# A fifth slot for attention probabilities, feed-forward buffers laid into idle parts of the weight buffers, a reordered start, and newly drawn priority lists

## The chip, the cores and the metric

The kernel runs on one core of a Trainium2 chip. The metric is the time of one execution in microseconds (us) of device time. Engines are named as in the profile: PE (matrix products; PEld is its weight load), DVE (vector), ACT (activation functions), POOL (GpSimd) and SP, which here only issues DMA transfers; ACT issues transfers too.

## What is computed

The reference is one transformer layer over 2048 tokens of width 128, in fp32:

```python
x = x + _layernorm(_L0_attn_ref(_layernorm(x), ...))
x = x + _layernorm(_L0_ffn_ref(_layernorm(x), ...))

def _L0_attn_ref(hidden, ...):                 # H=16 heads of 8, 4 key heads
    x = hidden
    x = x + global_latent_attn(rmsnorm(x, norm1_w), ...)   # causal over all 2048 tokens
    x = x + local_gqa_attn(rmsnorm(x, norm2_w), ...)       # window of 32 tokens
    return x                                   # both: rope, qk_norm, softmax(q k^T / sqrt(8)) v, wo

def _L0_ffn_ref(x, ...):
    h = layernorm(x) * ln_gamma + ln_beta
    sw1, sw2, ew1, ew2 = map(_bit_quant, ...)  # weights to -1, 0, +1 times a scale per row
    shared_out = silu(h @ sw1.T) @ sw2.T
    # 8 experts, the top one for each token, scaled by its softmax probability
    return shared_out + routed_out
```

## The kernel before

The tokens are handled in eight blocks of 256 (`BLOCKS`, b = 0 to 7). For each block the kernel runs the global attention (a = G), the local attention (a = L) and the feed-forward. The steps of one block and attention are: `stat` and `norm` (the statistics and the normalised rows, on DVE with POOL taking the roots), `xT` and `proj` (turn and project on PE; rope, squares and sums on DVE), three Newton steps for the query and key norms (POOL; for the first block of G and the last of L on DVE, `root`), `split` (DVE writes each query as two fp16 halves into `qe`) and `ksplit` (POOL does it for keys into `ke`), then a DMA transpose of each on SP (`qT`, `kT`), or, in the two blocks named in `TURNED`, a turn on PE with copies on ACT.

Attention goes by units: four heads of one key group against one or two key tiles. A unit is two halves of Q·K on PE into a pair of PSUM banks each (at most three of the four pairs hold scores), one exp per half on ACT into a slot of `prob` in SBUF, for diagonal tiles a mask on POOL, and P·V on PE (the product with the values). A unit's exp needs its slot, number n modulo `NP`, to be free, that is, the P·V of unit n - `NP` done. Then follow `oevac`, `oT`, `onT` and `wo` (scale by the row sum, turn, output projection). The weights of the feed-forward are turned into ternary values by DVE once, in the first hundred microseconds (`prep`, `limits`, 18 `ternary` steps, `bound`, `scales`). When only the last chain is left, PE runs filler products (`fill`, line 1226) in its gaps.

The order of the work on every engine is fixed when the program is built: `make_plan` walks the steps with a table of assumed durations, and takes on each engine the ready step with the highest urgency, which is its distance to the end plus a number from the table `PULL` (one number for each class of step and block); `KNOBS` holds a few more such numbers. Each engine then runs its list strictly in order and waits at semaphores. The loads of inputs stand at the start of the lists of SP and ACT.

Of the kernel before, what the change touches and what calls it, by code (L numbers as in the profile page):

```python
# [16 lines left out]
P = 128  # L17
# [45 lines left out]
NP = 4  # L63
# [6 lines left out]
LANDED = 20.2  # L70
# [8 lines left out]
def count(b):  # L79
    return BLOCKS[b][1]  # L80
# [47 lines left out]
class Steps:  # L128
# [24 lines left out]
    def weights(self):  # L153
        op = self.op
        op((PE, "weights"), 2.0, earliest=7.45)
        op((DVE, "weights"), 2.1, earliest=7.45)
        op((POOL, "weights"), 3.7)
        op((ACT_E, "weights"), 13.2)
        for k, t in enumerate((0.35, *[0.95] * 6, 1.8)):
            op((DVE, "prep", k), t, (DVE, "prep", k - 1) if k else (DVE, "weights"), earliest=LANDED)  # L160
# [10 lines left out]
    def front(self, a, b):  # L171
        op, p, g = self.op, b - 1, a == G
        old = lambda *k: [k] if b else []
        op((DVE, "stat", a, b), (0.69, 0.4), (DVE, "weights") if g else (DVE, "wo", G, b), *old(DVE, "norm", a, p),
           earliest=(9.5 if b else 7.0) if g else 0)
# [28 lines left out]
        op((DVE, "split", a, b), (2.95 + 0.8 * crowded, 1.6 + 0.4 * crowded), (POOL, "proj", a, b), *queries_read)  # L204
# [3 lines left out]
    def attend(self, a, b):  # L208
        op, p, g = self.op, b - 1, a == G
        for u in [(a, b, *u) for u in units_of(a, b)]:  # L210
# [8 lines left out]
            op(("Q", *u), whole, *([(ACT_E, "qturn", a, b), (ACT_E, "kturn", a, b)] if (a, b) in TURNED else [(SP, "qT", a, b), (SP, "kT", a, b)]), earliest=0 if g else LANDED)  # L219
# [7 lines left out]
    def close(self, a, b):  # L227
# [7 lines left out]
        op((PE, "wo", a, b), (0.53, 0.27), (ACT_E, "onT", a, b), earliest=LANDED, bank=[((DVE, "wo", a, b), 0)])  # L235
# [11 lines left out]
    def feed(self, b):  # L247
# [5 lines left out]
        op((DVE, "fparts", b), (0.7, 0.45), (ACT_E, "fhT", b), *([(DVE, "fout", p, count(p) - 1)] if b else []))  # L253
# [71 lines left out]
CLASS = {"weights": "weights", "prep": "weights", "bound": "weights", "ternary": "weights", "wturn": "weights", "scales": "weights",  # L325
# [1481 lines left out]
```

## Time and profile before

| | |
|---|---|
| median of three runs | 471.88 us (470.68 to 472.49) |
| the profiled execution's own time | 471.06 us |
| its span, first to last instruction | 469.3 us, mean granted TensorE clock 0.989 |
| PE busy | 419.9 us (89% of the span) |
| ACT busy | 346.5 us (74%) |
| DVE busy | 337.2 us (72%) |
| POOL busy | 190.1 us (41%) |

A busy time is the sum of an engine's instruction spans with overlaps counted once. Shares over the whole span mix stages that are held up by different things, so the stretches have to be read apart. About 243 of the PE instructions at the end are the fillers, which count as busy.

### The profile page before, as it was taken

To read this page: it belongs to the slowest core of one execution; us is meant where nothing else is said; L and a number is where in the kernel's file an instruction comes from. 1 tells how busy PE (TensorE), PEld (TensorE's weight loads), DVE (VectorE), ACT (ScalarE), POOL (GpSimd) and SP (SyncE) were. 2 spreads that over 40 slices of the span, in tenths; PEclk is the share of its full clock that TensorE was granted. 3 is DMA by queue.
4 is the path that set the end of the run, shared out by engine and by line. 5 is a ranking of instruction groups with operands and counts; after the bars stand their busy time and mean duration, and the time that the engine had idled before them with its cause. 6 is when DMAs were issued, how large, how long until landed. Compare 5 with 4: busy or idle time off the path is not lost.

```text
span 469.3 us, 15823 instructions
## 1 busy us (share of the span) xinstructions
PE 419.9 (89%) x6319; PEld 231.9 (49%) x6319; DVE 337.2 (72%) x964; ACT 346.5 (74%) x478; POOL 190.1 (41%) x454
## 2 busy tenths in 40 slices
PE   0356998889999999999999999999999999999998
PEld 0233444534455454455445555454454554755675
DVE  1699999974675868476584866676886787886465
ACT  0153789779999999988999998899787887326012
POOL 3279878664672457553152631221241021021101
PEclk9999799989999999999999999999999999999999
DMA  7604206340022003222020020000020000000000
GB/s 199 176 1 47 47 2 98 46 90 11 2 46 48 1 15 48 48 48 46 3 47 14 3 47 3 7 8 1 10 36 17 15 1 8 8 1 14 2 1 11
DMA packets 43272, 14.98 MB, mean 32 GB/s; under 512 B 36280, under 2 KB 42432, under 8 KB 43200
## 3 DMA queue, kind: packets, MB, share of 16 engines
q1 hardware_dynamic: 39776, 11.05, 13.4%
q10 hardware_dynamic: 3424, 2.92, 2.2%
q8 instruction: 51, 0.84, 0.8%
q14 instruction: 21, 0.17, 0.1%
HBM read 4.39 MB, written 1.05 MB: 12 GB/s over the span
## 4 chain that ended last, share of the span: by engine, by line
PE 54%; ACT 13%; DVE 12%; issue 10%; POOL 6%; DMA 3%; SPq 2%; ACTq 0%; DVEq 0%; POOLq 0%
PE psum L1246 18%; ACT prob L1039 12%; PE psum L1217 9%; PE psum L1226 6%; PE psum L1353 5%; PE psum L1342 5%; PE psum L1211 2%; PE psum L1153 1%; PE psum L1277 1%; PE psum L1312 1%; DMA qT<-qe_g 1%; DMA qT<-qe_l 1%; DMA rw<-in_L_ffn_router_w_dram 1%; PE psum L1259 1%; PE psum L1267 1%
## 5 line engine op out<-in xcount | busy, mean ns | idle before, releaser
L1039 ACT ACTIVATE prob<-psum 128x1024 f32<-128x1024 f32 (+3 forms) x352 | 303.1, 943 | 49.9 <-PE psum L1217 48.4
L1246 PE MATMUL psum<-prob,V 128*32 128x256 f32 (+3 forms) x3040 | 171.2, 352 | 5.9 <-POOL prob L955 4.2
L1246 PEld LDWEIGHTS psum<-prob,V 128*32 128x32 f32 x3040 | 78.4, 111 | 62.8 <-issue 25.3
L1217 PE MATMUL psum<-qT,kT 32*128 32x256 f16 (+3 forms) x1520 | 82.4, 256 | 15.0 <-ACT prob L1039 11.2
L1217 PEld LDWEIGHTS psum<-qT,kT 32*128 32x128 f16 x1520 | 29.2, 92 | 74.4 <-ACT prob L1039 42.8
L955 POOL TENSOR_SCALAR_AFFINE_SELECT prob<-prob 128x512 f32<-128x512 f32 x64 | 43.1, 690 | 26.9 <-ACT prob L1039 26.2
L973 POOL TENSOR_SCALAR frs<-fmv 128x1 f32<-128x1 f32 x16 | 3.4, 215 | 89.4 <-DVE fmv L1747 89.4
L1226 PE MATMUL psum<-band,identb 128*128 128x320 bf16 x243 | 36.0, 299 | 0.0
L1353 PE MATMUL psum<-t2T,h1p 128*128 128x512 f16 x128 | 30.3, 380 | 1.1 <-ACT prob L1039 0.8
L1342 PE MATMUL psum<-early,t1T 128*128 128x256 f16 x256 | 30.0, 273 | 0.0
L1226 PEld LDWEIGHTS psum<-band,identb 128*128 128x128 bf16 x243 | 23.3, 98 | 9.0 <-issue 0.6
L1342 PEld LDWEIGHTS psum<-early,t1T 128*128 128x128 f16 x256 | 24.3, 98 | 4.7 <-issue 2.0
L1728 DVE TENSOR_TENSOR early<-psum,oh 128x512 f32<-128x512 f32 x27 | 18.2, 684 | 10.6 <-PE psum L1353 10.6
L1687 DVE TENSOR_TENSOR early<-hp,psum 128x2048 f16<-128x2048 f16 x16 | 19.0, 1216 | 1.4 <-PE psum L1312 1.1
L1353 PEld LDWEIGHTS psum<-t2T,h1p 128*128 128x128 f16 x128 | 11.5, 97 | 15.5 <-issue 3.0
L1211 PE MATMUL psum<-band,identb 32*32 32x320 bf16 (+1 forms) x512 | 12.8, 302 | 2.7 <-ACT prob L1039 1.8
L1716 DVE SCALAR_TENSOR_TENSOR early<-early 128x512 f32<-128x512 f32 x8 | 5.5, 690 | 12.2 <-ACT early L1084 12.2
L1592 DVE TENSOR_TENSOR qe_g<-sinp_g,qe_g 128x256 f16<-128x256 f32 x16 | 14.0, 912 | 0.3
L885 POOL TENSOR_SCALAR frs<-fmv 128x2 f32<-128x2 f32 x8 | 1.5, 192 | 30.9 <-DVE fmv L1619 30.8
L1592 DVE TENSOR_TENSOR qe_l<-sinp_l,qe_l 128x256 f16<-128x256 f32 x16 | 13.6, 888 | 0.3
L1732 DVE TENSOR_TENSOR early<-early 128x512 f32<-128x512 f32 x16 | 11.3, 704 | 2.7 <-ACT early L1091 1.4
L1084 ACT ACTIVATE early<-early,tscale 128x512 f32<-128x512 f32 x8 | 5.8, 723 | 9.5 <-DVE early L1695 9.5
(239 smaller groups left out, 635.8 us busy)
## 6 DMA issues: line engine op xcount, KB each, us to landing
X<-in_L_attn_hidden_dram SPq DMA_DIRECT2D x8, 128.0 KB, 6.9
early<-in_L_ffn_expert_w_dram ACTq DMA_DIRECT2D x1, 1024.0 KB, 7.0
out_dram<-X SPq DMA_DIRECT2D x16, 64.0 KB, 1.5
band<-in_band_dram ACTq DMA_DIRECT2D x1, 320.0 KB, 3.8
rope<-in_rope_dram SPq DMA_DIRECT2D x1, 256.0 KB, 3.6
early<-in_L_ffn_shared_w_dram ACTq DMA_DIRECT2D x2, 128.0 KB, 9.7
qT<-qe_l SPq DMA_TRANSPOSE x14, 3.0
kT<-ke_g SPq DMA_TRANSPOSE x7, 4.0
```

Of the source, the lines that this page charges most:

```text
L955: pool.affine_select(out=d, in_=d, compare_op=ALU.is_ge, fill=0.0, base=0, pattern=[[0, 2], [0, 2], [1, P]], channel_multiplier=-1).then_i ...
L1039: act.activation(d, src, ACT.Exp, scale=float(HD) ** -0.5 * QSCALE ** -2).then_inc(exp_done, 1)
L1211: pe.matmul(psum[32 * k:32 * k + 32, at[m] + lo:at[m] + hi], identb[rows, rows], band[rows, k, lo:hi], start=True, stop=False, tile_positi ...
L1217: ins = pe.matmul(psum[:, at[m] + c:at[m] + c + w], kT[a][rows, t % kept[a], g, :], query_rows(a, b, g, rows, q, w), start=(a == G and k = ...
L1226: pe.matmul(psum[:, 512 * i:512 * i + 2 * P + 2 * WIN], identb[:], band[:, 0, :], start=True, stop=True, skip_group_check=True)
L1246: ins = pe.matmul(o[32 * m:32 * m + 32, at + q:at + q + w], V[a][:, t % kept[a], V_AT[g]:V_AT[g] + 32], prob[:, n % NP, m, c:c + w], start ...
L1342: ins = pe.matmul(bank(s)[:, 0:w], t1T[:, FT * e + f, :], hm[:, e, p, 0:w], start=(e == 0 and p == 0), stop=(e == NE - 1 and p == 1))
L1353: ins = pe.matmul(bank(s, j)[:], h1p[:, p, FT + f, P * i:P * i + P], t2T[:, 4 * j:4 * j + 4, f, :], start=(p == 0 and f == 0), stop=(p == ...
L1592: ins = dve.tensor_tensor(qe[a][:, i, :, 2:4, :], whole[:, i].unsqueeze(2).broadcast_to([P, H, 2, HD]), qe[a][:, i, :, 0:2, :], ALU.subtract)
L1687: dve.tensor_tensor(hm[:, :, :, P * i:P * i + P], h.unsqueeze(1).broadcast_to([P, NE, 2, P]), m.unsqueeze(2).broadcast_to([P, NE, 2, P]), ...
L1728: dve.tensor_tensor(sel[:, i, 4 * j:4 * j + 4, :], bank(s, j)[:].rearrange("p (e d) -> p e d", e=4), oh[:, i, 0, 4 * j:4 * j + 4].unsqueez ...
L1732: link(dve.tensor_tensor(sel[:, i, 0:4, :], sel[:, i, 0:4, :], sel[:, i, 4:8, :], ALU.add))
```

## The change

1. `NP` goes from 4 to 5: `prob` has a fifth slot. Room for it comes from `hp`, `fo`, `s1s` and `h1p`, which lose buffers of their own and become views of the unused ends of `early` and `early2` (the buffers of raw and ternary weights); `fparts` now has to come after the last ternary step.
2. The loads are dealt out anew. ACT issues only the six small ones that G's projection needs, and then one exp of a small constant. SP issues all others, 24 of them, x block by block among them and the four big feed-forward loads last. The semaphores are split to match (`ident_in`, `rope_in`, `wl_in`, `wf_in`).
3. DVE's first work is broken up into `casts`, `latent` and `weights`, so that statistics of block 0 no longer have to follow all of it.
4. `split` makes one cast and one subtraction of 256 columns into a new small buffer `qd`, and then two fp16 copies, 512 columns each, that spread the halves into `qe`; before it cast and subtracted already spread, in two pieces each.
5. The planner's table of durations follows, and `KNOBS` and `PULL` are drawn anew, which moves work everywhere between the start and the last 67 us.

```diff
-NP = 4
+NP = 5
...
-KNOBS = {"half1": 1215, "half0": 7208, "whole": 0.37, "look": 0.04, "merge": -1e+09, "stay": -1334}
+KNOBS = {"half1": -1232, "half0": 8427, "whole": 0.43, "look": 0.03, "merge": -1, "stay": 0}
...
-    "pvg": (-1040, -10582.6, -2949.7, -4356.5, -3052.2, -10217.1, -9838.6, -19794),
+    "pvg": (-12716.2, -7324, -30.6, -11072.4, 61.4, -9965.7, -7368.6, -18588.3),
...
-        hp = sb("hp", [P, 2, QB], F16)
+        hp = early[:, NE * QB + 2 * NE * P:NE * QB + 2 * NE * P + QB].bitcast(F16).rearrange("p (k q) -> p k q", k=2)
...
-        s1s = sb("s1s", [P, FT, QB])
...
-        h1p = sb("h1p", [P, 2, 2 * FT, QB], F16)
+        spare = early2[:, 6 * FT * QB:]
+        s1s = spare[:, 0:FT * QB].rearrange("p (f q) -> p f q", q=QB)
+        h1p = spare[:, FT * QB:].bitcast(F16).rearrange("p (k f q) -> p k f q", k=2, q=QB)
...
         def _(sp):
             sp.dma_start(X[:, tiles(0), :], x_v[:, tiles(0), :]).then_inc(x_in[0], 16)
-            sp.dma_start(ident[:], ident_d).then_inc(small_in, 16)
-            sp.dma_start(rope[:], rope_d).then_inc(small_in, 16)
-            sp.dma_start(wraw[G][:, 0:P], g_wq).then_inc(wa_in, 16)
...
+            sp.dma_start(ident[:], ident_d).then_inc(ident_in, 16)
+            sp.dma_start(rope[:], rope_d).then_inc(rope_in, 16)
+            sp.dma_start(X[:, tiles(1), :], x_v[:, tiles(1), :]).then_inc(x_in[1], 16)
+            sp.dma_start(wraw[L][:, 0:P], l_wq).then_inc(wl_in, 16)
...
+            for b in range(4, NB):
+                sp.dma_start(X[:, tiles(b), :], x_v[:, tiles(b), :]).then_inc(x_in[b], 16)
+            sp.dma_start(w1n[:, 0:NE * FT, :], ew1.rearrange("e (t p) d -> p (e t) d", p=P)).then_inc(wf_in, 16)
...
         def _(act):
             def weights():
-                act.dma_start(wraw[L][:, 0:P], l_wq).then_inc(wf_in, 16)
...
+                act.dma_start(kvd[:], g_kv_down).then_inc(wa_in, 16)
...
+                act.dma_start(rw[:], router_w).then_inc(wa_in, 16)
+                act.wait_ge(const_ready, 1)
+                act.activation(first_exp[:], mhalf[:, 0:1], ACT.Exp)
...
-                dve.wait_ge(small_in, 32)
                 dve.wait_ge(wa_in, 16 * 6)
-                dve.tensor_copy(identb[:], ident[:]).then_inc(prep_read, 1)
-                dve.tensor_copy(identh[:], ident[:]).then_inc(prep_read, 1)
-                wait_full(dve, s, 0)
-                dve.tensor_copy(kvdT[:], bank(s, 0)[0:32, 0:P]).then_inc(free(s, 0), 1)
...
-                for i in range(n):
-                    ins = dve.tensor_copy(qe[a][:, i, :, 0:2, :], whole[:, i].unsqueeze(2).broadcast_to([P, H, 2, HD]))
-                link(ins)
-                for i in range(n):
-                    ins = dve.tensor_tensor(qe[a][:, i, :, 2:4, :], whole[:, i].unsqueeze(2).broadcast_to([P, H, 2, HD]),
-                                            qe[a][:, i, :, 0:2, :], ALU.subtract)
+                hi, lo = [qd[a][:, k, 0:n] for k in range(2)]
+                link(dve.tensor_copy(hi, qn[a][:, 0:n, 0:P]))
+                link(dve.tensor_tensor(lo, qn[a][:, 0:n, 0:P], hi, ALU.subtract))
+                for k, half in enumerate((hi, lo)):
+                    ins = dve.tensor_copy(qe[a][:, 0:n, :, 2 * k:2 * k + 2, :].rearrange("p i h t d -> p (i h) t d"),
+                                          half.rearrange("p i (h d) -> p (i h) d", d=HD).unsqueeze(2).broadcast_to([P, n * H, 2, HD]))
                 ins.then_inc(part_ready[a], 1)
```

The first place is the start of DVE's list. `ident`, `wqkv_g` and `rwT` are weights and constants; `X` to `stats_g` are the statistics of a block, `Hn` and `xn_g` its normalised rows, and `cosp_g` opens the work behind the projection. Before:

```order
L1388 CAST identb<-ident 128x128
L1389 CAST identh<-ident 128x128
L1391 COPY kvdT<-psum 32x128
L1393 TENSOR_SCALAR wqkv_g<-wraw_g,nw_g 128x128
L1395 TENSOR_SCALAR wqkv_g<-psum,nw_g 128x64
L1399 COPY rwT<-psum 128x8
L1510 BN_STATS stats_g<-X 128x6 x2
L1513 BN_AGGR mv_g<-stats_g 128x2 x2
L1525 TENSOR_SCALAR Hn<-X,mv_g,rs_g 128x128
L1527 TENSOR_SCALAR xn_g<-X,mv_g,rs_g 128x128
```

Here the statistics follow six rows of work on weights. The same place now, from the first row on:

```order
L1531 BN_STATS stats_g<-X 128x6 x2
L1534 BN_AGGR mv_g<-stats_g 128x2 x2
L1401 CAST identb<-ident 128x128
L1402 CAST identh<-ident 128x128
L1546 TENSOR_SCALAR Hn<-X,mv_g,rs_g 128x128
L1548 TENSOR_SCALAR xn_g<-X,mv_g,rs_g 128x128
L1546 TENSOR_SCALAR Hn<-X,mv_g,rs_g 128x128
L1548 TENSOR_SCALAR xn_g<-X,mv_g,rs_g 128x128
L1407 COPY kvdT<-psum 32x128
L1531 BN_STATS stats_g<-X 128x6 x2
L1534 BN_AGGR mv_g<-stats_g 128x2 x2
L1412 TENSOR_SCALAR wqkv_g<-wraw_g,nw_g 128x128
```

The statistics of block 0 have moved from behind the weights to the front, and the weights stand behind the statistics of block 1. Further on (not shown) the normalisation of block 1 and the statistics of block 2 stand ahead of the first row with `cosp_g`; before only the normalisation of block 1 did.

The second place is ACT's list up to its first copy for the projection (`xT_g`). Before, the end of its fourteen loads:

```order
L993 DMA gb<-in_L_ffn_ln_beta_dram 128x1
L994 DMA early<-in_L_ffn_expert_w_dram 128x16x128
L995 DMA early<-in_L_ffn_shared_w_dram 128x2x128
L996 DMA early<-in_L_ffn_expert_w_dram 128x8x256
L997 DMA early<-in_L_ffn_shared_w_dram 128x256
L1004 ACT_TABLE_LOAD
L1004 COPY xT_g<-psum 128x256 x2
```

The table load stands behind the big loads. And now, whole:

```order
L1003 DMA kvd<-in_L_attn_g_kv_down_dram 128x32
L1004 DMA kvup<-in_L_attn_g_k_up_dram 32x32
L1005 DMA kvup<-in_L_attn_g_v_up_dram 32x32
L1006 DMA wraw_g<-in_L_attn_g_wq_dram 128x128
L1007 DMA nw_g<-in_L_attn_norm_w_dram 128x1
L1008 DMA rw<-in_L_ffn_router_w_dram 8x128
L1010 ACT_TABLE_LOAD
L1010 ACTIVATE first_exp<-mhalf 128x1
L1017 COPY xT_g<-psum 128x256 x2
```

The four big loads (`early`) have left ACT's list, and the table load stands ahead of any wait for data of the projection.

The third place is DVE's list from the first `split` to the projection work of block 1 (`sinp_g` holds the scaled queries, `qd_g` and `qe_g` the halves). Before:

```order
L1587 TENSOR_TENSOR sinp_g<-qk_g,ny_g 128x2x128
L1589 CAST qe_g<-sinp_g 128x16x16 x2
L1592 TENSOR_TENSOR qe_g<-sinp_g,qe_g 128x16x16 x2
L1510 BN_STATS stats_g<-X 128x6 x2
L1513 BN_AGGR mv_g<-stats_g 128x2 x2
L1549 TENSOR_TENSOR cosp_g<-psum,rope 128x320
```

Four of these rows read or write halves spread over the heads. Now:

```order
L1610 TENSOR_TENSOR sinp_g<-qk_g,ny_g 128x2x128
L1612 CAST qd_g<-sinp_g 128x256
L1613 TENSOR_TENSOR qd_g<-sinp_g,qd_g 128x256
L1615 COPY qe_g<-qd_g 128x32x16 x2
L1546 TENSOR_SCALAR Hn<-X,mv_g,rs_g 128x128
L1548 TENSOR_SCALAR xn_g<-X,mv_g,rs_g 128x128
L1546 TENSOR_SCALAR Hn<-X,mv_g,rs_g 128x128
L1548 TENSOR_SCALAR xn_g<-X,mv_g,rs_g 128x128
L1572 TENSOR_TENSOR cosp_g<-psum,rope 128x320
```

One subtraction has gone, the copies are new, and the four rows of block 2's normalisation have taken the place of block 2's statistics ahead of block 1's projection work.

## Rows read from the trace of the kernel before

**Rows 1.** Busy time by stretch: us; each engine's busy us (instructions); granted clock; DMA share, GB/s

```profile
0.00:29.60 29.60, 7.62 (x36) 5.21 (x36) 15.12 (x56) 4.25 (x8) 11.62 (x25) 1.00 0.55 149
...
43.50:110.00 66.50, 59.01 (x881) 29.08 (x881) 58.20 (x186) 55.87 (x74) 48.94 (x112) 0.92 0.32 51
110.00:402.10 292.10, 279.84 (x4662) 148.81 (x4662) 204.50 (x565) 260.34 (x342) 108.25 (x271) 1.00 0.11 21
402.10:469.30 67.20, 64.67 (x664) 44.30 (x659) 46.14 (x131) 19.98 (x47) 9.24 (x20) 1.00 0.02 5
```

**Rows 2.** Timeline, 0 to 36 us: start, us, engine, line, operation, [idle before <-releaser]

```profile
8.58 0.23 DVE L1388 CAST identb<-ident 128x128 bf16<-128x128 f32 x1 [8.58 <-DMA rw<-in_L_ffn_router_w_dram]
...
10.69 0.47 DVE L1510 BATCH_NORM_STATS2 stats_g<-X 128x6 f32<-128x128 f32 x2
...
13.55 0.35 DVE L1525 TENSOR_SCALAR Hn<-X,mv_g,rs_g 128x128 f32<-128x128 f32 x1 [2.10 <-POOL rs_g L899]
14.77 0.48 DVE L1510 BATCH_NORM_STATS2 stats_g<-X 128x6 f32<-128x128 f32 x2
...
18.56 0.49 DVE L1549 TENSOR_TENSOR cosp_g<-psum,rope 128x320 f32<-128x320 f32 x1
...
23.79 0.42 DVE L1587 TENSOR_TENSOR sinp_g<-qk_g,ny_g 128x256 f32<-128x256 f32 x1
...
24.78 2.00 DVE L1592 TENSOR_TENSOR qe_g<-sinp_g,qe_g 128x256 f16<-128x256 f32 x2
...
27.37 0.46 DVE L1549 TENSOR_TENSOR cosp_g<-psum,rope 128x320 f32<-128x320 f32 x1
...
29.59 0.82 PE L1217 MATMUL psum<-qT,kT 32*128 32x256 f16 x12 [0.86 <-ACT kT L1012]
```

**Rows 3.** Line L812, the load of x for block 0, in the view by line

```profile
DMA to landing us min/median/max: 3.2/3.2/3.2
```

**Rows 4.** Line L822, the loads of x for blocks 1 to 7

```profile
L822 SPq DMA_DIRECT2D X<-in_L_attn_hidden_dram x7: 402/471/864, 5.1 to 8.5; - x7
...
DMA to landing us min/median/max: 4.0/8.5/9.1
```

**Rows 5.** Chain that ended last, 28 to 105 us: start, us, what

```profile
36.45 1.21 POOL ke_g L942
37.67 1.35 SPq L836
39.07 4.36 DMA qT<-qe_g
43.47 0.40 PE psum L1217 x8
```

**Rows 6.** Form of single lines on DVE: ns min/median/max, first and last start

```profile
L1589 DVE CAST qe_g<-sinp_g x16: 279/293/718, 24.2 to 200.3; 128x256 f16<-128x256 f32 x16
...
L1592 DVE TENSOR_TENSOR qe_g<-sinp_g,qe_g x16: 417/714/1376, 24.8 to 201.2; 128x256 f16<-128x256 f32 x16
```

**Rows 7.** Groups by line and shape on DVE: busy us, mean ns, idle before

```profile
L1718 DVE CAST h1p<-early 128x512 f16<-128x512 f32 x8 | 3.9, 482 | 0.3
```

**Rows 8.** Timeline of ACT, block 2's first exp and block 3's

```profile
62.63 1.73 ACT L1039 ACTIVATE prob<-psum 128x768 f32<-128x768 f32 x2 [0.52 <-PE psum L1217]
...
89.22 1.94 ACT L1039 ACTIVATE prob<-psum 128x1024 f32<-128x1024 f32 x2 [0.69 <-PE psum L1217]
```

**Rows 9.** Timeline of DVE, 68 to 88 us

```profile
68.36 0.34 DVE L1602 RECIPROCAL rec_g<-psum 128x32 f32<-128x32 f32 x1
...
81.89 0.15 DVE L1447 COPY top<-psum 128x2 f32<-128x2 f32 x1
...
87.44 0.48 DVE L1549 TENSOR_TENSOR cosp_g<-psum,rope 128x320 f32<-128x320 f32 x1
```

**Rows 10.** Waits: engine, line, what it waited for: us in total, times, longest

```profile
PE psum L1246 <- POOL prob L955: 4.2, 3, 3.1
```

**Rows 11.** Timeline of DVE and PE, 418 to 424 us

```profile
418.69 0.42 DVE L1587 TENSOR_TENSOR sinp_l<-qk_l,ny_l 128x256 f32<-128x256 f32 x1
...
421.75 0.62 PE L1175 MATMUL psum<-identh,qe_l 128*128 128x128 f16 x8 [0.50 <-DVE qe_l L1592]
```

More of the change, by code:

```diff
@@ L154, in weights @@
         op = self.op
[L155 to L158, printed above, removed]
+        op((DVE, "casts"), 0.5, earliest=4.6)
+        op((PE, "latent"), 0.45, earliest=LANDED_G)
+        op((DVE, "latent"), 0.3, (PE, "latent"))
+        op((PE, "weights"), 0.9, (DVE, "latent"))
+        op((DVE, "weights"), 0.75, (PE, "weights"), (DVE, "casts"))
+        op((POOL, "weights"), 4.5)
+        op((ACT_E, "weights"), 5.3)
         for k, t in enumerate((0.35, *[0.95] * 6, 1.8)):
-            op((DVE, "prep", k), t, (DVE, "prep", k - 1) if k else (DVE, "weights"), earliest=LANDED)
+            op((DVE, "prep", k), t, (DVE, "prep", k - 1) if k else (DVE, "weights"), earliest=LANDED if k else LANDED_L)
         for i, (t, off) in enumerate(((0.95, -0.3), (3.4, -2.6))):
@@ L322, in levels @@
     return level
-CLASS = {"weights": "weights", "prep": "weights", "bound": "weights", "ternary": "weights", "wturn": "weights", "scales": "weights",
+CLASS = {"weights": "weights", "prep": "weights", "bound": "weights", "casts": "weights", "latent": "weights", "ternary": "weights", "wturn": "weights", "scales": "weights",
          "stat": "front", "norm": "front", "xT": "front", "proj": "front", "ksplit": "front", "split": "front", "kT": "front",
@@ L418, in make_plan @@
     ready, ended = dict(steps.earliest), {}
-    waiting, order, free = [[] for _ in range(5)], [[] for _ in range(5)], [0.0] * 4 + [9.0]
+    waiting, order, free = [[] for _ in range(5)], [[] for _ in range(5)], [0.0] * 4 + [18.0]
     queues = [[("Q", a, b, *u) for b in range(NB) for u in units_of(a, b)] for a in (G, L)]
@@ L670, in build @@
         qe = two("qe", [P, 2, H, 4, HD], F16)
+        qd = two("qd", [P, 2, 2, P], F16)
         ke = two("ke", [P, 2, KVH, 4 * 2, 2, HD], F16)
@@ L1753, in fout @@
                 dve.tensor_tensor(X1[:, t, :], X1[:, t, :], fl[:], ALU.add).then_inc(y_ready, 1)
-            run = {"weights": weights, "prep": prep, "bound": bound, "ternary": ternary, "scales": scales,
+            run = {"casts": casts, "latent": latent, "weights": weights, "prep": prep, "bound": bound, "ternary": ternary, "scales": scales,
                    "stat": stat, "norm": norm, "proj": proj, "root": root, "split": split,
```

115 lines of the change are left out of this document (65 added, 50 removed).

## The prediction

> **What bounds the kernel now.** I read the table of stretches first [rows 1]. From 110 to 402 us PE is busy 279.8 of 292.1 us at full clock, ACT 260.3 and DVE 204.5: this stretch is PE's, and 12.3 us without PE work is all that a better order can win there, unless it takes work away, which nothing here does. The tail from 402 us looks as full, but its PE time contains the fillers; it is a chain. The first 110 us are the other place: PE works 7.6 of the first 29.6 us, and up to 110 us the clock averages 0.92.
>
> The timeline of the start [rows 2] then says what is late. DVE does nothing until 8.58, when the last small weight has landed. Weights come first, the statistics of block 0 only at 10.69. They take 0.76 (POOL's roots, 2.10, end at 13.55), the normalised rows 1.2 (to 14.77). DVE next does block 1's statistics and rows, and reads block 0's projection only at 18.56. The squares, sums and roots take 5.2 (to 23.79), `split` 3.0 (last subtractions 24.78 + 2.00), the turns through PE and ACT 2.8, and the first scores begin at 29.59. All that follows to block 3 waits, block by block, on such a chain: for block 1 the chain of work that ended last runs through POOL's key split (36.45 + 1.21), SP's key transpose at 37.67, the query transpose at 39.07 that lands 4.36 later, and Q·K at 43.47 [rows 5].
>
> **The head, part 2 and 3.** x of block 0 lands 3.2 after its issue [rows 3], so near 4.0 (an estimate: the issue put in the first microsecond). From statistics to normalised rows is 14.77 - 10.69 = 4.1, so rows at 8.1. Behind them, in the new order, DVE has `kvdT` (0.3, estimate from the 0.23 cast of the same size [rows 2]), block 1's statistics 0.8, POOL's roots 2.1 (the weights fit into this wait), block 1's rows 1.2 and block 2's statistics 0.8: 13.3, against 18.56, so 5.3 earlier. That wants x of block 1 by 8.4 and of block 2 by 12.5. Their loads took 4.0 at the least and 8.5 in the median [rows 4]; issued as fourth and ninth on SP, with the median they come near 10.8 and 13.2 (estimate), and the projection is read at about 15.7: 2.9 earlier. The six small loads that PE and DVE need stand alone on ACT now; before they were among nine that had landed by 8.58, which I take as the bound (+0.3 at most, since the roots' wait hides it). I take 5.3: the low end needs the loads that come first on an emptier queue to be as slow as those of blocks 4 to 7 before.
>
> The moved loads cost nothing on their own queues: SP's 24 issues take until about 19 us (estimate from 1.35 and less for one), and its first transpose, needed at 37.67 - 5.8, waits for POOL. ACT sheds eight issues. The big weights, which land last, are wanted by DVE's `prep` in a gap of at least a microsecond; without that cover 1 us.
>
> **Split, part 4.** Before: one product 0.42, two casts of 0.29 to 0.72, two subtractions of 0.42 to 1.38 [rows 6]. New: 0.42, one cast (0.29), one subtraction (0.42), two spreading copies of 512 columns. No such copy runs before; the nearest row is the cast of 512 columns in `h1p`, 0.48 [rows 7]. Sum 2.1, bounds 1.7 (copies at the cast's 0.29) and 3.0 (copies at 0.93 each, if they are held up like the subtractions). First scores: 13.3 + 5.2 + 2.1 + 2.8 = 23.4, that is 6.2 earlier. The subtraction's spread of 0.42 to 1.38 arises beside POOL's key split. The Trainium skill's "SBUF — State Buffer" says under "Who interferes with whom" that such DVE operations lock a port pair shared with GpSimd, the second to issue blocking fully; by it split and key split would run after each other and scores begin at about 24.6 (estimate), the sum being 1 us worse. In the rows of before they overlap, so I go by these.
>
> Behind the split DVE now has block 2's four rows (1.2) where it had its statistics (0.6), so block 1's projection is read at 13.3 + 5.2 + 2.1 + 1.2 = 21.8 instead of 27.37: 5.6 earlier, and block 1's Q·K starts near 37.9 instead of 43.47. Block 2's first exp goes from 62.63 [rows 8] to about 57.0.
>
> **Where part of it is lost.** Block 3's first exp stood at 89.22 [rows 8]. Before, DVE did its query split ahead of the work on the bounds, 81.89 to 87.44 [rows 9], 5.5 long; in the new list this work stands ahead of the split, beginning when the output turn of 68.36 has gone to about 62. The split then ends at 79 to 80.5 rather than near 81.9, and the queries land 4 us later, at 83.6 or so. ACT's work up to block 3 took 62.63 to about 88.5, 25.9 us, so it is free at 57.0 + 25.9 = 82.9. Both meet: first exp near 84.0, **5.2 earlier**. Bounds: 2.5 (the x loads late) and 6.2 (nothing lost).
>
> **The fifth slot and the new order, parts 1 and 5.** The slot lets an exp run one unit further ahead of P·V, and so PE defer P·V while the next scores are made. ACT and PE do the same exps and products. What can come back is idle time of PE between 110 and 402 us: 12.3 us at most [rows 1]. Counted over PE's order, before 37 of 176 units begin their scores with three units unread (the limit, as four slots allow), now 17 begin with four. So the slot is used, but for a tenth of the units; I take a quarter of the idle time, **3 us**, bounds 0 and 6. The views of buffers cost nothing by themselves: `fparts` now follows the last ternary step, but both stand in DVE's list, the ternary steps ahead of block 0's `fparts` as before, so no wait between engines is added.
>
> **The tail.** From the product of the router of block 6 on, PE's order is the same row for row. There the local split of block 7 runs from 418.69 and PE waits for it, 0.50, to 421.75 [rows 11]. 3.0 becomes 2.1: **0.9 earlier** (0 to 1.3).
>
> **Sum.** -5.2 - 3 - 0.9 = -9.1, against the profiled execution's own 471.06 (span 469.3 and 1.8 outside it, itself 0.8 below the median): 462.0.
>
> **Rivals.** (a) More: the order gets most of PE's idle time back, 6 to 8 us of 12.3, and the head its 6.2: 455 to 459. For it: ACT is only 89% busy there. Against it: the idle time is spread in many short waits, and an order fixed ahead always leaves some.
> (b) Less: x loads late (-2.5), the slot gives 0 to 2: 465.5 to 469.4. For it: the median of 8.5 us [rows 4]; against: those loads queued behind others that have now moved. The Trainium skill's "DMA: Bandwidth & Descriptors" says under "Issuing engines are not separate DMA queues" that loads of SP and ACT share the same engines, which would make this the likelier; the share of 0.55 over the first 29.6 us [rows 1] shows no full queue on the average.
> (c) No change: DVE's bound work ahead of block 3's split costs its whole 5.5, and the slot is never what an exp waits for; what the head won is spent waiting. 471.06 less 0 to 0.9: 470.2 to 471.
> (d) Slower: an order that sends PE to P·V of masked units early. A diagonal unit's P·V waits for POOL's mask, and POOL also carries Newton steps and key splits; before, this cost 4.2 us in three waits [rows 10]. With four units outstanding instead of three the masks come in denser groups; if each of the 16 global diagonal units of blocks 4 to 7 made PE wait 0.7 us, +11, the sum would be 471.06 - 5.2 - 0.9 + 11 = 476. It decides from 8.5 us of such waits on, as the other terms are then eaten. Against it: the extra slot is just what allows P·V to be put off.
>
> **How the numbers follow.** Forecast (459 to 465.5): 0.50; (a) 0.14; (b) 0.20; (c) 0.10; (d) 0.06. Half a per cent, 2.4 us, is about what a measurement of this kernel can tell from no change; forecast, (a) and (b) are all faster by more, 0.84; same 0.10; slower 0.06. The range leaves out half of (a), most of (c) and (d): 455.5 to 469.4.
>
> **What would show it.** Right: statistics of block 0 near 4, projection read near 13.3, first scores near 23.4, block 1's Q·K near 38, block 3's first exp near 84; `split` 2.1 us; PE's idle time in the middle stretch 9 us instead of 12.3; the tail shorter by 0.9 and no more. Wrong: POOL's masks among PE's long waits; DVE's projection of block 0 held by a load of x; an exp of block 3 that waits for queries after 86; copies in `split` of over 0.9 us; a middle stretch whose PE idle time stays at 12.

## The result, and the profile after

The changed kernel takes 467.18 us (median of ten, 465.93 to 469.76) against 471.32 in the same comparison: a ratio of 0.9924, 95% interval 0.9901 to 0.9947. (Ratios here are of means; the intervals behind them are all 95%.) It is faster, by less than 1%: 4.1 us in medians, 3.6 in means, and not the 9.1 forecast. The start gave as much as was forecast of it; the new order with the fifth slot, which was to add 3 us, took some of it back. One execution of e4 below (495.5 us) is over 1.5% above the fastest of its kernel, counts as slow and is left out of that kernel's median and ratio.

The start, in the timeline of the changed kernel (start, us, engine, line, operation, idle before and what ended it), beside [rows 2, 5]:

```profile
3.17 0.48 DVE L1531 BATCH_NORM_STATS2 stats_g<-X 128x6 f32<-128x128 f32 x2 [3.17 <-DMA X<-in_L_attn_hidden_dram]
...
6.26 0.37 PE L1121 MATMUL psum<-ident,kvd 128*32 128x128 f32 x1 [6.26 <-DMA rw<-in_L_ffn_router_w_dram]
6.66 0.35 DVE L1546 TENSOR_SCALAR Hn<-X,mv_g,rs_g 128x128 f32<-128x128 f32 x1 [2.17 <-POOL rs_g L918]
...
12.55 0.46 DVE L1572 TENSOR_TENSOR cosp_g<-psum,rope 128x320 f32<-128x320 f32 x1
...
17.75 0.42 DVE L1610 TENSOR_TENSOR sinp_g<-qk_g,ny_g 128x256 f32<-128x256 f32 x1
...
23.48 0.87 PE L1232 MATMUL psum<-qT,kT 32*128 32x256 f16 x16 [0.44 <-ACT kT L1025]
...
37.80 0.92 PE L1232 MATMUL psum<-qT,kT 32*128 32x256 f16 x12
...
87.34 0.35 PE L1232 MATMUL psum<-qT,kT 32*128 32x256 f16 x8 [1.89 <-DMA kT<-ke_g]
```

The projection is read at 12.55 instead of 18.56, the first scores start at 23.48 instead of 29.59, block 1's at 37.80 instead of 43.47. Block 3's start at 87.34. The row of 89.22 in [rows 8], which the prediction took for block 3's first exp, is one of block 2's last; block 3's first scores stood at 93.21 before, and its first exp, a diagonal one of 768 columns, at 93.59, so they come 5.9 earlier.

By stretch (us; busy us of PE, PEld, DVE, ACT, POOL with instructions; granted clock; DMA share, GB/s), beside [rows 1]:

```profile
0.00:29.60 29.60, 12.47 (x70) 7.70 (x70) 21.86 (x70) 10.14 (x17) 15.62 (x41) 1.00 0.54 149
...
110.00:402.10 292.10, 277.61 (x4584) 149.93 (x4582) 202.88 (x559) 254.66 (x332) 105.79 (x263) 0.98 0.13 21
402.10:467.50 65.40, 62.68 (x638) 42.79 (x637) 44.81 (x128) 19.40 (x46) 9.12 (x20) 1.00 0.02 6
```

PE has 4.9 us more work behind it at 29.6 us. From 110 us on it is idle longer, 292.1 - 277.6 = 14.5 us where it was 12.3, and its clock, 1.00 before, is 0.98. The same view in steps of 2 us shows where:

```profile
230.00:232.00 2.00, 1.56 (x42) 1.12 (x44) 1.02 (x4) 2.00 (x5) 0.00 (x0) 0.98 0.11 30
232.00:234.00 2.00, 2.00 (x44) 0.75 (x36) 0.84 (x6) 1.14 (x3) 0.00 (x0) 0.50 0.04 8
234.00:236.00 2.00, 2.00 (x25) 1.47 (x24) 0.89 (x4) 1.99 (x3) 0.00 (x0) 0.66 0.00 0
...
324.00:326.00 2.00, 0.95 (x18) 0.52 (x18) 1.93 (x7) 1.40 (x2) 0.31 (x1) 1.00 0.00 0
...
328.00:330.00 2.00, 2.00 (x30) 0.87 (x30) 1.81 (x8) 1.67 (x3) 0.00 (x0) 0.50 0.13 37
330.00:332.00 2.00, 2.00 (x54) 0.64 (x48) 0.52 (x4) 0.30 (x1) 0.00 (x0) 0.50 0.00 0
332.00:334.00 2.00, 2.00 (x56) 0.99 (x52) 0.00 (x0) 1.37 (x4) 0.00 (x0) 0.50 0.04 8
334.00:336.00 2.00, 2.00 (x42) 1.56 (x34) 1.05 (x4) 1.03 (x2) 0.00 (x0) 0.92 0.00 0
```

Twice the clock falls from 2.4 to 1.2 GHz (0.50), for about 3.4 and 6.8 us, both times where PE is at local scores (blocks 3 and 5) and has stood still for a part of the microseconds before. The second time it had waited 1.05 us for a row of block 4's feed-forward. At the half level PE did up to 5.1 us less work: (0.04 + 1.00 + 0.68) + (0.24 + 3 x 1.00 + 0.16), the shortfall of the clock times 2 us over the steps from 230 to 236 and from 326 to 336, of which one (326 to 328, at 0.88) is not shown. The time at the half level is twice this shortfall.

The profiled execution took 469.2 us. The sixteen executions of the changed kernel (ten here, six of the first experiment) fall into two groups by mean granted clock: ten with 0.989 or more took 465.3 to 467.3 us (mean 466.5), six with 0.985 or less 468.9 to 469.8 (mean 469.4). Two of the sixteen were traced, both of the lower group and both with these two falls. A mean does not say where a clock fell: that the upper group is without falls in the middle is inferred, not shown.

### The profile page after: what moved, and what is told of

Same layout as the page of the kernel before. It is cut to its first block, busy times and chain, and to the rows that moved or that the text cites. A ratio compares the mean times of both kernels' runs of the same rounds, so it can differ in the third digit from the quotient of the medians.

```text
span 467.5 us, 15826 instructions
## 1 busy us (share of the span) xinstructions
PE 420.0 (90%) x6320; PEld 234.3 (50%) x6320; DVE 337.8 (72%) x964; ACT 347.2 (74%) x478; POOL 188.8 (40%) x454
## 3 DMA queue, kind: packets, MB, share of 16 engines
HBM read 4.39 MB, written 1.05 MB: 12 GB/s over the span
## 4 chain that ended last, share of the span: by engine, by line
PE 52%; DVE 17%; ACT 11%; issue 9%; POOL 4%; DMA 1%; SPq 0%; ACTq 0%; DVEq 0%; POOLq 0%
PE psum L1261 17%; ACT prob L1052 10%; PE psum L1232 9%; PE psum L1241 6%; PE psum L1357 5%; PE psum L1368 4%; PE psum L1226 2%; DVE early L1505 2%; PE psum L1327 2%; PE psum L1168 1%; DVE early L1501 1%; PE psum L1292 1%; PE psum L1274 1%; DMA kT<-ke_g 1%; PE psum L1309 1%
## 5 line engine op out<-in xcount | busy, mean ns | idle before, releaser
L1261 PEld LDWEIGHTS psum<-prob,V 128*32 128x32 f32 x3040 | 80.5, 112 | 67.1 <-issue 26.1
L1232 PE MATMUL psum<-qT,kT 32*128 32x256 f16 (+3 forms) x1520 | 78.5, 261 | 16.8 <-ACT prob L1052 12.1
L1368 PE MATMUL psum<-t2T,early 128*128 128x512 f16 x128 | 30.3, 380 | 0.1
L1710 DVE TENSOR_TENSOR early<-early,psum 128x2048 f16<-128x2048 f16 x16 | 19.0, 1217 | 3.9 <-PE psum L1327 3.6
L1368 PEld LDWEIGHTS psum<-t2T,early 128*128 128x128 f16 x128 | 11.6, 98 | 14.1 <-issue 1.7
L1226 PE MATMUL psum<-band,identb 32*32 32x320 bf16 (+1 forms) x512 | 15.0, 319 | 1.9 <-ACT prob L1052 0.8
L945 POOL TENSOR_SCALAR nv_l<-ss_l 128x40 f32<-128x40 f32 x7 | 1.6, 223 | 34.5 <-DVE ss_l L1586 34.5
L1634 DVE TENSOR_TENSOR X<-psum,X 128x256 f32<-128x256 f32 x8 | 3.4, 424 | 16.2 <-PE psum L1292 16.2
L1718 DVE TENSOR_TENSOR early<-psum,early 128x256 f32<-128x256 f32 x16 | 6.6, 417 | 8.0 <-PE psum L1357 7.9
L1226 PEld LDWEIGHTS psum<-band,identb 32*32 32x32 bf16 x512 | 5.7, 88 | 13.0 <-ACT prob L1052 7.2
```

Of the source, the lines that this page charges most:

```text
L1226: pe.matmul(psum[32 * k:32 * k + 32, at[m] + lo:at[m] + hi], identb[rows, rows], band[rows, k, lo:hi], start=True, stop=False, tile_positi ...
L1232: ins = pe.matmul(psum[:, at[m] + c:at[m] + c + w], kT[a][rows, t % kept[a], g, :], query_rows(a, b, g, rows, q, w), start=(a == G and k = ...
L1261: ins = pe.matmul(o[32 * m:32 * m + 32, at + q:at + q + w], V[a][:, t % kept[a], V_AT[g]:V_AT[g] + 32], prob[:, n % NP, m, c:c + w], start ...
L1368: ins = pe.matmul(bank(s, j)[:], h1p[:, p, FT + f, P * i:P * i + P], t2T[:, 4 * j:4 * j + 4, f, :], start=(p == 0 and f == 0), stop=(p == ...
L1710: dve.tensor_tensor(hm[:, :, :, P * i:P * i + P], h.unsqueeze(1).broadcast_to([P, NE, 2, P]), m.unsqueeze(2).broadcast_to([P, NE, 2, P]), ...
```

## The experiments

Two theories stood at the start. **A**: the middle loses by its clock. **B**: the middle loses by its order, through PE's waits, whatever the clock does. A third, **C**, was that an earlier start is spent waiting in any order. To keep orders apart from the rest, some kernels follow a given order instead of choosing by urgency. In the edits, `...` stands for rows left out, and words in square brackets for a list too long to print:

```diff
+FORCED = [[('latent',),('xT',0,0),('weights',),('proj',0,0), ...], ...]
...
+                options[e] = [o for o in options[e] if o[2][0] != "qk" and entry(o) == nxt]
```

**The changed kernel again** (e1_again, no edit).

> The changed kernel once more, unchanged. Theory A (what the start won is lost in the middle because the granted clock falls twice between 110 and 402 us, at 232 and at 328 us in the profiled execution, 9 us at the half level in which PE does some 4.6 us less work): executions with a mean clock of 0.989 or more take 464.5 to 466 us by span, those at 0.985 or below about 467.5, and the falls come at the same local attention units. Theory B (the middle loses to longer idle time of PE, 14.5 instead of 12.3 us, whatever the clock): no relation of time and mean clock, and PE idle again 14 to 15 us between 110 and 402 us.

466.88 us, 0.9919 (0.9888 to 0.9951). The profiled execution, 469.75 us, has the falls at the same two places; the fastest, at a mean clock of 0.996, takes 465.26. So time goes with the clock, as A says; but the execution at 0.996 is still 3.3 us above the forecast, and PE's idle time in the profiled one was 14.7 us, as B says. This execution also tells falls apart by place. Like the first profiled one it spent 10.2 us at the half level in the middle; in the first 110 us it spent 20.5 against 3.4 (summed as above from the 2 us steps). It took only 0.55 us longer. So, as far as one pair of executions shows, 17 us more of half clock in the first 110, part of it while PE stood idle, cost little.

**The start alone** (e2_head_only): the changed kernel's loads and list starts, from there the order of before, four slots, the old `split`.

```diff
+FORCED = [the changed kernel's lists up to block 1's projection (DVE), block 2's xT (PE, ACT), block 0's ksplit (POOL), then those of before]
+SLOTS = 4    # prob[:, n % SLOTS], and the wait for the P.V of unit n - SLOTS
-                hi, lo = [qd[a][:, k, 0:n] for k in range(2)]
+                for i in range(n):
+                    ins = dve.tensor_copy(qe[a][:, i, :, 0:2, :], whole[:, i].unsqueeze(2).broadcast_to([P, H, 2, HD]))
```

> The old order of every engine, four slots, the old split; new are only the loads, the table load and the start of the lists up to block 1's projection. Theory A (the new order loses, the start wins): 5 to 6 us faster than before, 465.5 to 466.5. Theory C (an earlier start is spent waiting by block 3, whatever the order): within 1.5 us of before, 470 to 471. In both the first scores start near 24.3 us (the old split takes 0.8 longer).

465.75 us (464.82 to 466.15), 0.9880 (0.9856 to 0.9903): 6.0 us less in medians, no smaller a gain than that of the whole change, which took 466.88 in the same comparison. C falls. Its stretches:

```profile
43.50:110.00 66.50, 60.64 (x911) 30.09 (x910) 55.75 (x178) 56.44 (x76) 45.15 (x99) 0.93 0.31 51
110.00:402.10 292.10, 279.96 (x4634) 150.43 (x4635) 207.04 (x563) 256.65 (x337) 106.97 (x269) 1.00 0.11 21
```

With the old order the middle keeps full clock and 12.1 us of idle PE, as before. The first scores began at 23.57, where the changed kernel has 23.48, so the old `split` cost 0.1 us here and not the 0.8 expected.

**The new order with the old start** (e3_old_head).

```diff
+FORCED = [the lists of before up to block 2's rows and block 3's statistics, then the changed kernel's]
-                act.dma_start(kvd[:], g_kv_down).then_inc(wa_in, 16)
+                act.dma_start(wraw[L][:, 0:P], l_wq).then_inc(wl_in, 16)
...
+                act.dma_start(w2n[:, NE, :], sw2).then_inc(wf_in, 16)
```

> The new order, five slots and the new split, but the old loads and the old start of the lists up to the statistics of block 3. Theory A (the new order itself loses about 5 us in the middle): 470.5 to 475, not faster than before by more than 1 us. The prediction's terms (order and slot 3, split 0.9): 467 to 468.

474.38 us, 1.0060 (1.0039 to 1.0080): 2.7 us slower than before, with five slots and the new split. PE was idle 14.2 us in the middle and its clock fell there too (at 184 us):

```profile
110.00:402.10 292.10, 277.93 (x4638) 150.59 (x4639) 204.13 (x561) 258.82 (x339) 109.41 (x272) 0.99 0.13 21
```

Without the new start the new order is a loss. By itself this could be a matter of fit, as the order was drawn for the new start; but with that start it loses too, 467.5 in the mean of e1 against 465.6 of e2. The two together refute the term.

**Four slots in the new order** (e4_four_slots).

```diff
-NP = 5
+NP = 4
+SLOTS = 4
+FORCED = [PE: each start of scores with four units outstanding, and those queued behind it (27 units), goes behind the P.V of unit n - 4; the rest unchanged]
```

> The changed kernel with four slots of probabilities; the units that began their scores with four others unread (and those queued behind them) go behind the product that frees their slot, all else in the order of the changed kernel. If the fifth slot carries the new order: 3 us or more slower than the changed kernel, 470 or above. If the slot is worth nothing by itself: within 1 us of the changed kernel, 466 to 468.

488.30 us in the median of five, 1.0384 (1.0342 to 1.0426), 21 us above the changed kernel; PE idle 26.8 us in the middle, clock 0.95. With its 27 units put back in this way, the new order cannot do without the slot. That does not make the slot a gain over the old order.

**The start with the new split, and with five slots** (e5_head_split, e6_head_slot_split): the order of before in both.

```diff
-                for i in range(n):
-                    ins = dve.tensor_copy(qe[a][:, i, :, 0:2, :], whole[:, i].unsqueeze(2).broadcast_to([P, H, 2, HD]))
+                hi, lo = [qd[a][:, k, 0:n] for k in range(2)]
...
-SLOTS = 4
+SLOTS = 5
```

The first edit alone is e5, both are e6.

> The start alone (the old order, four slots) with the new split. The prediction's term for the split in the tail, 0.9, and a second gain where block 0's first scores wait for a split (0.8): 1 to 2 us faster than the start alone, 464 to 465. Rival: the splits lie beside other work everywhere but in the tail, 0 to 0.9: 465 to 466.

> The same with five slots: every engine's order stays the old one, only the exps may start before the product that four slots would make them wait for. If the slot is worth something by itself: 1 us or more below the run with four slots. If an order drawn for four slots cannot use it: the same within 0.5 us.

466.04 us, 0.9878 (0.9855 to 0.9902), and 465.60, 0.9863 (0.9838 to 0.9888). Neither differs from the start alone (465.75) by more than the intervals. In an order drawn for four slots the fifth is worth nothing that can be measured, and the new split neither. For the slot this had to be so: the planner lets PE begin the scores of unit n only when the P·V of unit n - `NP` stands ahead of them in PE's list, so an order drawn for four slots has each slot free by the time its scores are made. The trace of the kernel before has ACT waiting for scores only, between 110 and 402 us, and never for a P·V to free a slot (waits of its exps: us in total, times, longest):

```profile
ACT prob L1039 <- PE psum L1217: 28.6, 49, 2.0
```

A slot can thus help only by letting PE choose another order. The changed order does use it (17 units begin with four outstanding, in the prediction's count) and is slower; an order better drawn for five slots was not run, so what it could gain stays open.

**Fillers among the local scores** (e7_fill_local).

```diff
+                if a == L and b in (3, 5):
+                    o = at[heads[0]]
+                    pe.matmul(psum[:, o:o + 2 * P + 2 * WIN], identb[:], band[:, 0, :], start=True, stop=True, skip_group_check=True)
...
+                if b == 4:
+                    for _ in range(4):
+                        pe.matmul(bank(s)[:, 0:2 * P + 2 * WIN], identb[:], band[:, 0, :], start=True, stop=True, skip_group_check=True)
```

> The changed kernel with 15 filler products more: one ahead of each of the 11 local score products of blocks 3 and 5, where the clock fell at 232 and 328 us, and four in the 1 us gap ahead of block 4's feed-forward turn at 324 us. They compute nothing that is used. Theory A (the clock costs the middle some 4.6 us): one or both falls vanish in the profile, and the time is 1 to 3 us below the changed kernel, 464 to 466, its slowest executions gone. Rival (the falls hit work that others hide, and the time is lost to waits): no gain, or 1 to 2 us slower by the fillers' own time, 467 to 469.

468.36 us (467.86 to 468.86), 0.9932 (0.9914 to 0.9951). The stretches of this kernel at the same places:

```profile
232.00:234.00 2.00, 2.00 (x49) 1.22 (x48) 1.34 (x6) 1.92 (x4) 0.00 (x0) 1.00 0.03 8
...
330.00:332.00 2.00, 2.00 (x65) 0.98 (x57) 0.92 (x6) 0.92 (x2) 0.00 (x0) 1.00 0.11 33
...
110.00:402.10 292.10, 278.21 (x4617) 150.99 (x4615) 204.91 (x564) 256.52 (x336) 105.98 (x263) 1.00 0.13 21
```

Both falls are gone from the profile, and the six executions lie within 1 us. But they lie at 468.4, 1.9 above the mean of the changed kernel's ten of higher clock, as the second expectation has it. The fillers' own time is of that size: 22 of them take 3.16 us in the tail, 0.14 each, so the fifteen of this run 2.2 at most (an estimate; four stand in a gap). That the falls cost time is seen in the two groups of the changed kernel, not here; that they are not the whole loss is seen here, as with full clock PE is still idle 13.9 us.

**The old numbers, planned anew** (e8_old_numbers): `KNOBS` and `PULL` of before, all else changed.

```diff
-    "pvg": (-12716.2, -7324, -30.6, -11072.4, 61.4, -9965.7, -7368.6, -18588.3),
+    "pvg": (-1040, -10582.6, -2949.7, -4356.5, -3052.2, -10217.1, -9838.6, -19794),
```

> The changed kernel with the urgency numbers of before, so that the order is planned anew from them for five slots, the new start and the new split. If the loss in the middle is that of the newly drawn numbers: faster than the changed kernel, near 464. If any order planned for an earlier start loses as much: 466 to 472.

517.53 us, 1.0977 (1.0939 to 1.1014): neither expectation came near. The order that these numbers give for the new steps leaves PE idle 24.5 us in the middle, at a clock of 0.95. A test of "the old numbers" is thus none of the old order; those with the order given are.

**One wait moved** (e9_fht_later): block 4's feed-forward turn, for which PE stood 1.05 us, goes two steps later.

```diff
-('qk',0,7,1,1,2),('fhT',4),('pv',0,7,1,0),('qk',1,5,0,0,2),('frouter',4),('qk',1,5,1,0,0),('qk',1,5,1,0,1)
+('qk',0,7,1,1,2),('pv',0,7,1,0),('qk',1,5,0,0,2),('fhT',4),('qk',1,5,1,0,0),('qk',1,5,1,0,1),('frouter',4)
```

> The changed kernel with one edit in PE's order: block 4's feed-forward turn, for which PE stood 1.05 us at 324 us, goes two steps later (behind a product of probabilities and values and the first local scores of block 5), and its router product two steps later too. If that wait brings on the fall of the clock at 328 us: the fall is gone in the profile, PE's idle time between 110 and 402 us is 1 us shorter, and the time is 1 to 2.5 us below the changed kernel (466.9 in the last comparison), 464.5 to 466. If the fall comes from the local scores themselves: it stays, and the time is 0 to 1 us lower.

472.77 us, 1.0011 (0.9997 to 1.0025): both expectations miss, and some 5 us are lost against the changed kernel. PE now waits 1.7 us for an exp and 1.1 for DVE a few microseconds later (busy 0.38 of the 2 us from 328), and the clock falls at 330 all the same. Moving a step to where its wait is gone made larger waits behind it, so this run does not tell which of the two brings on the fall. Up to 324 us its order is that of the changed kernel, and yet its clock does not fall at block 3's local scores:

```profile
232.00:234.00 2.00, 1.56 (x50) 1.08 (x46) 0.81 (x3) 2.00 (x5) 0.00 (x0) 1.00 0.11 33
234.00:236.00 2.00, 2.00 (x55) 1.04 (x48) 1.23 (x8) 1.72 (x5) 0.00 (x0) 1.00 0.04 8
```

**Fillers in the first 105 us** (e10_early_fill), on the kernel of e6.

```diff
+        if len(order[PE]) > 9 and free[PE] < 105:
+            while t > free[PE] + FILL / clock.rate + 0.02 and (fit := banks.pick(free[PE], 1)):
+                order[PE].append(("fill", fit[0], banks.gate[fit[0]]))
```

> The old order with the new start, split and five slots (465.6 in the last comparison), and fillers in PE's gaps up to 105 us, 84 in all; they compute nothing that is used. In the first 110 us the clock fell twice, some 7 to 11 us at the half level. If this costs time: both falls go or shrink and the time is 1 to 3 us lower, 462.5 to 464.5, the best of all. If the chains there wait for other engines anyway, or the fillers come in PE's way: 465 to 467.

467.33 us, 0.9893 (0.9871 to 0.9915). Only one fall is left in the profile (96 to 100 us; e6 has two), yet it is 1.7 us slower than e6: DVE's part of block 0's output turn comes at 44.3 instead of 41.7, with fillers ahead of it on PE. The intervals of the two runs overlap, so the loss is not sure; that nothing is gained is. It fits e1, where 17 us more of half clock in the first 110 came with 0.55 us more time.

**The old split in the changed kernel** (e11_old_split).

```diff
-                link(dve.tensor_copy(hi, qn[a][:, 0:n, 0:P]))
+                for i in range(n):
+                    ins = dve.tensor_copy(qe[a][:, i, :, 0:2, :], whole[:, i].unsqueeze(2).broadcast_to([P, H, 2, HD]))
```

> The changed kernel with the old split of two casts and two subtractions, nothing else. By the prediction's term the tail becomes 0.9 us longer and block 0's first scores come 0.9 later: 467.5 to 468.5. By the trace, where the new split beside POOL's key split takes 2.92 us instead of 3.0: within 0.5 us of the changed kernel, 466.5 to 467.5.

470.96 us, 0.9972 (0.9951 to 0.9993), outside both expectations, and the time goes with the clock again: two executions at 0.989 or more took 466.8 and 467.8, ten at 0.982 or less 468.0 to 472.1. Among the ten it does not (0.974 took 468.0, 0.978 up to 472.1), as a mean does not say where the falls lay. The profiled one took 466.8, and shows no fall in the middle:

```profile
324.00:326.00 2.00, 0.78 (x11) 0.49 (x14) 1.93 (x7) 1.32 (x2) 0.39 (x1) 1.00 0.00 0
...
328.00:330.00 2.00, 2.00 (x62) 0.95 (x58) 1.73 (x8) 1.55 (x3) 0.07 (x1) 1.00 0.13 37
...
110.00:402.10 292.10, 277.12 (x4618) 150.75 (x4611) 208.71 (x567) 257.18 (x338) 107.12 (x263) 1.00 0.13 21
```

The same order, the same gap at 324 us (here PE busy 0.78 of 2 us), no fall, and 4 to 5 us less than most of its fellows, none of which was traced. So in the new order the clock falls at these places in some traces (both of the changed kernel) and not in others; what decides it is not shown. In the two executions of high clock the old split costs 0.8 (mean 467.3 against 466.5), which two executions cannot make sure.

**The old order again** (e12_old_order_again, the kernel of e6 without an edit).

> Once more the old order with the new start, the new split and five slots, to see whether it stays ahead of the changed kernel (0.9919 and 0.9924 of before). If the new order is what costs: 0.985 to 0.989 of before again, mean clocks of 0.989 or more in every execution, and no fall of the clock between 110 and 402 us. If the earlier run was luck: 0.990 to 0.993.

466.65 us, 0.9895 (0.9879 to 0.9912): between the two expectations. The eleven executions of this kernel have a mean of 465.6, the sixteen of the changed one 467.6, 2.0 apart with an interval of some 1.2 to either side. Two had a mean clock below 0.989, against the expectation; the profiled one of these (0.982) fell only in the first 76 us and took 463.75. Its order gives the best mean here, with e2's, on code whose only difference from the changed kernel is the order behind the start.

## Why the prediction was wrong, step by step

**The start: right in size, partly by luck.** 5.2 was forecast, 6.0 measured alone (0.9880). The sub-steps lie within 0.9 us: statistics 3.17 (forecast 4.0), projection 12.55 (13.3), first scores 23.48 (23.4), block 1's 37.80 (37.9). That the first scores meet their number is luck: the projection came 0.75 earlier than forecast, and `split` took 2.98 (17.75 to the turn on PE at 20.73) instead of 2.1. The x loads were not late: that of block 1 landed 3.6 us after its issue, those of blocks 2 and 3 after 2.4, against the 4.0 to 9.1 of [rows 4]. So rival (b) fails in its first half, the late loads. In its second, that the slot gives 0 to 2, it was nearer than the forecast, though not low enough, and the measured 467.2 lies in its interval, and so in the stated range of 455.5 to 469.4, for that reason and not by the sum. The loads in flight on SP's and ACT's queues at once made the first ones no later than before. The Trainium skill's "DMA: Bandwidth & Descriptors" ("Issuing engines are not separate DMA queues") has them run on the same engines; no run here shows that this cost anything.

The part said to be lost at block 3 was wrong in its base: 89.22 was not block 3's row. Its first scores moved by 5.9, so the 1 us that was taken off there should have stayed. They waited 1.89 for the key transpose; SP issued that at 83.05, behind the query transpose of 81.77, and this one waited for DVE's query split, which ended at 81.74 and not at the 79 to 80.5 forecast. The first exp came at 87.72, not at 84.0, and still 5.9 earlier than the true row.

**The fifth slot and the new order: the step that failed.** The prediction gave it 3 us earlier, "bounds 0 and 6", from the idle time of PE between 110 and 402 us: what an order might win there was taken as won in part, and no loss was allowed. Measured, start, order, slot and split together have a mean of 467.6, the start alone 465.6, so what was added to the start makes the kernel **2.0 us slower** (an interval of some 1.0 to either side) where order, slot and split were to make it 3.9 faster. In the ten executions of higher clock it is 466.5, 0.9 slower (0.7 to either side); the six of lower clock, 2.9 us longer each, add the other 1.1 to the mean, and that this is the falls in the middle is inferred from two traces. Without the new start the same order loses 2.7 (e3). The places are the waits of PE in the middle stretch (engine, line, what it waited for: us in total, times, longest; the largest rows of each). The changed kernel:

```profile
PE psum L1232 <- ACT prob L1052: 6.6, 23, 0.5
PE psum L1261 <- ACT prob L1052: 1.3, 3, 0.5
PE psum L1301 <- DVE fh L1665: 1.0, 1, 1.0
PE psum L1232 <- DVE X L1634: 0.8, 1, 0.8
PE psum L1226 <- issue: 0.6, 3, 0.2
```

The start alone, with the order of before:

```profile
PE psum L1264 <- ACT prob L1084: 5.9, 23, 0.5
PE psum L1258 <- ACT prob L1084: 1.2, 3, 0.6
PE psum L1400 <- ACT prob L1084: 0.7, 2, 0.6
PE psum L1293 <- ACT prob L1084: 0.7, 2, 0.5
```

The waits for exps, which a slot was to shorten, are the same: 23 of them, 6.6 and 5.9 us. They are PE waiting for score banks that ACT has still to read, at most half a microsecond each, and more slots don't touch that. New are two single waits for DVE, 1.0 and 0.8. So the idle time was not the slots' to give back, which is the half of rival (c) that came true: the slot is never what an exp waits for. Why the clock falls in this order, in some executions, and in no trace of the old one between 110 and 402 us stays open; in e7, with more PE work at these places, it held, and e11 shows it can hold without.

**The split: mis-sized.** 2.1 was forecast where POOL splits keys alongside, with 3.0 as the upper bound; it is 2.92, and 3.0 before. In the tail of the changed kernel:

```profile
417.03 0.43 DVE L1610 TENSOR_TENSOR sinp_l<-qk_l,ny_l 128x256 f32<-128x256 f32 x1
417.49 0.29 DVE L1612 CAST qd_l<-sinp_l 128x256 f16<-128x256 f32 x1
417.82 0.77 DVE L1613 TENSOR_TENSOR qd_l<-sinp_l,qd_l 128x256 f16<-128x256 f32 x1
418.40 1.20 POOL L961 TENSOR_TENSOR ke_l<-kn_l,ke_l 128x512 f16<-128x512 f32 x1
418.62 1.33 DVE L1615 COPY qe_l<-qd_l 128x512 f16<-128x512 f16 x2
```

At block 3, with POOL at rows of two columns instead of a key split, the same steps take 1.72:

```profile
80.02 0.41 DVE L1610 TENSOR_TENSOR sinp_g<-qk_g,ny_g 128x256 f32<-128x256 f32 x1
80.46 0.29 DVE L1612 CAST qd_g<-sinp_g 128x256 f16<-128x256 f32 x1
80.79 0.43 DVE L1613 TENSOR_TENSOR qd_g<-sinp_g,qd_g 128x256 f16<-128x256 f32 x1
81.25 0.49 DVE L1615 COPY qe_g<-qd_g 128x512 f16<-128x512 f16 x2
```

The two copies, issued while POOL's subtraction runs to 419.60, take 1.33 instead of 0.49: the first was issued 0.22 behind POOL's subtraction, took 1.13 and ended at 419.75. The Trainium skill's "SBUF — State Buffer" ("Who interferes with whom") says that of a DVE instruction in a 2-port mode, which a copy can enter, and a GpSimd one the second to issue blocks fully; the trace agrees for this copy. The prediction's estimate by that rule was first scores at 24.6, which leaves 3.3 for the split (24.6 less 13.3, 5.2 and 2.8); the 2.98 measured there is nearer to this than to 2.1, and the first scores came at 23.48 only since the projection was early. Setting the rows of before against the rule gave a price that was too low. Those rows had the same waiting in them, in the subtractions of up to 1.38 of [rows 6]; the new form moved it to the copies.

**The tail: right in size by chance.** From block 6's router product (398.28) to the end it is 69.2 us, 70.1 before. But from DVE's row behind the last G output turn on (402.52; 404.20 before) it is 65.0, 65.1 before: the split gained under 0.1. The 0.9 is another thing. PE's order is not the same row for row from the router product on, as the prediction has it: one P·V, 1.07 us long, stood behind that product and now stands ahead of it.

**No masks as a bound.** PE's waits for POOL's masks total 5.6 us, 5.4 of it one wait in block 0 (34.8 us); rival (d) did not come about. For rival (c), what the start won was not spent waiting: e2 keeps it to the end.

## What to carry to other kernels

An idle time in a busy stretch is a bound on what an order can win, not an estimate; read first which waits make it up, and whether the resource added is what ends them. Where an order is drawn anew, give it a loss in the range, and test it apart from the rest by running the old order on the new code: here that one kernel gives the whole gain and more. When executions of one kernel differ by 0.5% and the mean granted clock differs with them, compare groups of like clock before explaining a median, and trace one of each group, as the mean does not tell where a clock fell. A forecast that is met at one point can hide two misses that cancel: check each term against its own rows.

## What the runs showed of the hardware that was not expected

- With the same order up to a place, the clock falls there in one execution and not in another: at block 3's local scores it fell to 0.50 in the traces of the changed kernel and of e1, and stayed at 1.00 in those of e9 and e11. The times of the changed kernel's executions fall apart with their mean clock, 465.3 to 467.3 and 468.9 to 469.8.
- What a half clock costs depends on where it falls: two executions of the changed kernel with 10.2 us of it each in the middle, and 3.4 and 20.5 us of it in the first 110 us, took 469.2 and 469.75 us.
- A DVE copy of 512 fp16 columns takes 0.29 us in the median of 32, 0.27 at the least, and 1.13 when it is issued behind POOL's subtraction of 1.20:

```profile
L1615 DVE COPY qe_l<-qd_l x16: 273/294/1130, 68.5 to 419.7; 128x512 f16<-128x512 f16 x16
```
